# Relative attention rewritten: minimum subtracted on GpSimd, differences transposed, exponential taken from PSUM

**Profiler page.** How to read it: one execution, slowest core, us unless ns; L and a number is a source line. 1 busy time by engine, 2 the same in 40 slices (tenths; PEclk the granted TensorE clock), 3 DMA queues, 4 the chain that set the end, 5 groups by cost and what they waited for, 6 DMA issues and landing times. The chain is left out here.

```text
span 1737.7 us, 29763 instructions
## 1 busy us (share of the span) xinstructions
PE 1337.7 (77%) x8808; PEld 854.6 (49%) x8808; DVE 1050.0 (60%) x3462; ACT 731.9 (42%) x1715; POOL 379.0 (22%) x602
## 2 busy tenths in 40 slices
PE   7898972536898878884371898789995688879998
PEld 5676762433444444453260565356663244345665
DVE  6777756524656656685730665167664677347676
ACT  6788840115656556660020255332221166622221
POOL 4443330651000000001272465300001321010000
PEclk9999985675766777895575699589997589979999
DMA  3000021135654646764024531000002433000001
GB/s 116 1 1 0 1 69 46 25 49 149 201 167 152 194 147 182 199 166 115 8 33 73 144 100 40 11 11 18 18 18 52 108 90 77 3 15 14 18 18 37
DMA packets 143340, 125.53 MB, mean 72 GB/s; under 512 B 12355, under 2 KB 137622, under 8 KB 143222
## 3 DMA queue, kind: packets, MB, share of 16 engines
q1 hardware_dynamic: 137590, 119.91, 24.9%
q0 software_dynamic: 5632, 4.20, 1.8%
HBM read 68.17 MB, written 54.00 MB: 70 GB/s over the span
## 5 line engine op out<-in xcount | busy, mean ns | idle before, releaser
L1816 DVE TENSOR_REDUCE a_nmax<-a_ps_n 128x2 f32<-128x512 f32 (+1 forms) x256 | 150.3, 618 | 76.5 <-PE a_ps_n L1622 40.0
L2130 ACT ACTIVATE f_act_h<-f_ps_a 128x512 f32<-128x512 f32 x136 | 81.2, 597 | 268.0 <-PE f_ps_a L2102 268.0
L2152 DVE SCALAR_TENSOR_TENSOR X<-f_ps_y,f_gate,X 128x128 f32<-128x128 f32 x544 | 153.3, 344 | 44.0 <-PE f_ps_y L2114 42.2
L2114 PEld LDWEIGHTS f_ps_y<-f_w,f_hT 128*128 128x128 f32 x1088 | 143.0, 193 | 73.1 <-issue 60.2
L1750 ACT ACTIVATE a_pT<-a_ps_w 128x512 f32<-128x512 f32 (+1 forms) x256 | 134.1, 545 | 105.7 <-PE a_ps_w L1607 104.3
L1160 ACT ACTIVATE a_prob<-a_sneg,a_nmax 128x256 f32<-128x256 f32 x256 | 116.1, 500 | 104.8 <-DVE a_nmax L1151 98.6
L2114 PE MATMUL f_ps_y<-f_w,f_hT 128*128 128x128 f32 x1088 | 145.2, 277 | 8.6 <-DVE f_hT L2144 8.6
L2102 PE MATMUL f_ps_a<-f_zT,f_w 128*128 128x512 f32 x272 | 142.8, 607 | 0.0
L2103 PE MATMUL f_ps_b<-f_zT,f_w 128*128 128x512 f32 x272 | 141.1, 601 | 0.0
L2144 DVE TENSOR_TENSOR f_hT<-f_ps_b,f_act_h 128x512 f32<-128x512 f32 x136 | 94.1, 692 | 72.2 <-PE f_ps_b L2103 62.9
L1151 DVE CUSTOM_DVE_ANT_0 a_sneg<-a_ps_n,a_shifted 128x256 f32<-128x256 f32 x256 | 97.9, 420 | 65.7 <-PE a_ps_n L954 55.1
(11 more groups left out here) (321 smaller groups left out, 2779.6 us busy)
## 6 DMA issues: line engine op xcount, KB each, us to landing
a_scr<-a_psb SPq DMA_DIRECT2D x64, 514.0 KB, 4.6
a_shifted<-a_scr SPq DMA_DIRECT2D x64, 512.0 KB, 5.6
f_w<-in_experts SPq DMA_DIRECT2D x34, 192.0 KB, 2.4
a_stacks<-a_hi SPq DMA_DIRECT2D x32, 192.0 KB, 2.3
a_qT<-a_stacks SPq DMA_DIRECT2D x32, 192.0 KB, 3.3
a_kT<-a_stacks SPq DMA_DIRECT2D x32, 192.0 KB, 4.1
a_stacks<-a_mid SPq DMA_DIRECT2D x32, 128.0 KB, 1.9
f_wd<-in_W_down SPq DMA_DIRECT2D x4, 512.0 KB
```

The source lines that it names most:

```text
L1816: nc.vector.tensor_reduce(pair_columns(nmax[:, b % 2, it, :], quad, s), scores_bank(b, n)[:, :, 0:keys_of(it)], AX.X, ALU.max, negate=True ...
L2114: mm = nc.tensor.matmul(ps_y[c % 2][:, t, :], hT[:, c % 2, t * P:(t + 1) * P], w[:, k, 2, :], start=True, stop=True)
L2152: added = nc.vector.scalar_tensor_tensor(x, ps_y[c % 2][:, t, :], gate[:, c * CT + t, bass.ds(e + k, 1)], x, ALU.mult, ALU.add)
```

**Starting point.**

| | before |
|---|---|
| median of 3 runs | 1749.72 us (1741.87 to 1752.57) |
| profiled execution, its own time | 1739.41 us |
| its span | 1737.7 us |
| mean granted TensorE clock | 0.809 |
| busy: PE, DVE, ACT, POOL | 77%, 60%, 42%, 22% |
| first and last `sneg` of the stage | 423.1 and 779.4 us |

**Computes.**

```python
q = heads(x @ Wq + bq); k = heads(x @ Wk + bk); val = heads(x @ Wv + bv)   # 16 heads of 8
pos = (_sinusoid_pos_emb(S, D) @ Wp + bp).reshape(S, H, P).transpose(1, 0, 2)
content_score = jnp.einsum('bhsp,bhtp->bhst', q + u, k)
pos_score = _relative_shift(jnp.einsum('bhsp,htp->bhst', q + v, pos))
weights = jax.nn.softmax((content_score + pos_score) / jnp.sqrt(P), axis=-1)
out = jnp.einsum('bhst,bhtp->bhsp', weights, val)
return out.transpose(0, 2, 1, 3).reshape(B, S, D) @ Wo + bo
```

**Change tried.**

`narrow_attention` is replaced by `relative_attention`. GpSimd subtracts the minimum from `sneg` in place, TensorE transposes the difference, and ScalarE takes the exponential of the transposed 128x512 tile from PSUM and writes `pT` itself. The rings grow (`sneg` 4 to 8, `qvT` and `v1` one to two), two of the four stack transposes of a batch pass through `ps_w` rather than `ps_t`, and the position scores run 18 groups ahead instead of 13. All 128 groups are written out as steps of one sequence, with each piece of work at a fixed offset.

```diff
-        def act_prob(act, b, n):
-            for r, h in enumerate(hs):
-                done = nc.scalar.activation(prob[:, n % 4, r, :], sneg[:, n % 4, r, :], ACT.Exp, bias=nmax[:, it, h:h + 1],
-                                            scale=-1.0)
...
-        def dve_pT(dve, b, n):
-            nc.vector.tensor_copy(dst, ps_t[n % 2][:].rearrange("p (r j i) -> p r j i", r=2, j=PER)).then_inc(S["pT"], 1)
...
+        def pool_less(pool, m):
+            quad, it, s, hs = group(m % GROUPS)
+            pool.wait_ge(S["nmax"], m + 1)
+            for r, h in enumerate(hs):
+                of = sneg[:, m % RING_S, r, :]
+                less = nc.gpsimd.tensor_scalar(of, of, nmax[:, it, h:h + 1], None, ALU.subtract)
+            less.then_inc(S["less"], 1)
...
+        def pe_transpose_p(pe, m):
+            pe.wait_ge(S["less"], m + 1)
+            wait_if(pe, S["expd"], m - 1)
+            for r in range(2):
+                for jt in range(PER):
+                    mm = nc.tensor.transpose(ps_t[m % 2][:, (2 * r + jt) * P:(2 * r + jt + 1) * P],
+                                             sneg[:, m % RING_S, r, jt * P:(jt + 1) * P], ident[:])
+            mm.then_inc(S["p_tr"], 1)
...
+        def act_exp(act, m):
+            act.wait_ge(S["p_tr"], m + 1)
+            wait_if(act, S["pv"], QUADS * (b - 1) + quad + 1)
+            nc.scalar.activation(dst, ps_t[m % 2][:].rearrange("p (r j i) -> p r j i", r=2, j=PER), ACT.Exp, scale=-1.0
+                                 ).then_inc(S["expd"], 1)
...
-            LAG, POS = 3, 3
-            TURN_V, PROJECT, TURN_Q, TURN_K = 2, 8, 12, 14
...
+LAG, LEAD = 4, 18
+        NORM, TURN_X, PROJECT = -39, -35, -31
+        STACK_V, TURN_V = -28, -23
+        STACK_Q, TURN_Q, STACK_K, TURN_K = -20, -13, -18, -9
+        VALUES, BACK0, BACK1 = 9, 16, 23
+        STEPS = range(NORM, TOTAL + BACK1 + 6 - GROUPS)
...
+        def pe_transpose_qv(pe, b, h):
+            pe.wait_ge(S["qv3"], PER * b + PER)
+            pe_transpose_stack(ps_wb[h], qv3, h, S["qv_tr"])
```

More of the change, by code:

```diff
@@ L645, in narrow_attention @@
         kT = [sb(f"kT{i}", [P, PAIRS, SEQ], BF16) for i in range(2)]
+        qvT = [sb(f"qvT{i}", [P, PAIRS, SEQ], BF16) for i in range(2)]
+        posT = sb("posT", [P, PAIRS, SEQ], BF16)
         qr = sb("qr", [P, PER, DM])
         kr = sb("kr", [P, PER, DM])
+        vr = sb("vr", [P, PER, DM])
+        qu = sb("qu", [P, PER, DM])
+        qv = sb("qv", [P, PER, DM])
+        posn = sb("posn", [P, PER, DM])
+        psb = sb("psb", [P, 4, QUAD, SEQ + 1])
+        shifted = sb("shifted", [P, PER, HEADS, SEQ])
+        sneg = sb("sneg", [P, RING_S, 2, SEQ])
         nmax = sb("nmax", [P, PER, HEADS])
@@ L653, in narrow_attention @@
         oT = sb("oT", [P, SEQ])
+        scr = nc.dram_tensor(f"{stage}_scr", [BATCH, HEADS, SEQ * (SEQ + 1)], F32)
         ps_x = ps("ps_x", [P, 512])
@@ L671, in narrow_attention @@
[L671 to L697, removed]
@@ new lines, in relative_attention @@
+        ps_wb = [t[:].rearrange("p a i -> p (a i)").bitcast(BF16).rearrange("p (c i) -> p c i", i=SEQ) for t in ps_w]
+        S = semaphores(nc, stage, """stats var vareps rstd xn xn_T xT qkv_mm qkv qv qv_hi qv3 qv_tr qvT_a qvT_b qu q_hi q3 q_tr qT_a qT_b
+            k_hi k3 k_tr kT_a kT_b dve_stack dve_stack_v pool_stack pscores psb written0 written1 written2 written3
+            shifted0 shifted1 shifted2 shifted3 scores nmax less p_tr expd v1 pv oU turned rinv o o_tr oT r x
+            zeroed pos_mm posn pos3 pos_tr prepare posT_a posT_b""")
@@ L708, in slots @@
             return v[:, :, first:first + (n - 1) * step + 1:step, :]
[L710 to L771, removed]
@@ L774, in pe_transpose_x, with rows, half_of, upto @@
-        def pe_transpose_x(pe, b):
[L775 to L780, removed]
+        def rows(s):
+            return slice(SLOT * s, SLOT * s + SLOT)
+        def half_of(t, h):
+            return t[:, h * PAIRS // 2:(h + 1) * PAIRS // 2, :]
+        def upto(b):
+            return min(max(b, 0), BATCH)
@@ new lines, in is_step, with batch_at, pe_transpose_stack @@
+        def is_step(m):
+            return 0 <= m < TOTAL
+        def batch_at(g, offset):
+            b, n = divmod(g - offset, GROUPS)
+            return [b] if n == 0 and 0 <= b < BATCH else []
+        def pe_transpose_stack(bank, t3, h, done):
+            for c in range(PAIRS // 2):
+                for it in range(PER):
+                    r = h * PAIRS // 2 + c
+                    mm = nc.tensor.transpose(bank[:, c, it * P:(it + 1) * P],
+                                             t3[:, it, 2 * r:2 * r + 2, :].rearrange("p h s -> p (h s)"), ident_bf[:])
+            mm.then_inc(done, 1)
@@ new lines, in pe_positions @@
+        def pe_positions(pe):
+            for it in range(PER):
+                nc.tensor.matmul(ps_x[:, it * DM:(it + 1) * DM], embT[:, it * P:(it + 1) * P], wp[:], start=True,
+                                 stop=True).then_inc(S["pos_mm"], 1)
+            pe.wait_ge(S["pos3"], PER)
+            for h in range(2):
+                pe_transpose_stack(ps_tb[h], k3, h, S["pos_tr"])
+        def pe_transpose_x(pe, b):
+            pe.wait_ge(S["xn"], PER * b + PER)
+            if b == 0:
+                pe.wait_ge(S["posn"], PER)
+            wait_if(pe, S["x"], PER * (b - 3))
+            wait_if(pe, S["xT"], b)
@@ new lines, in pe_transpose_qv, with pe_transpose_q, pe_transpose_k, pe_pscores @@
+        def pe_transpose_qv(pe, b, h):
+            pe.wait_ge(S["qv3"], PER * b + PER)
+            pe_transpose_stack(ps_wb[h], qv3, h, S["qv_tr"])
+        def pe_transpose_q(pe, b, h):
+            pe.wait_ge(S["q3"], PER * b + PER)
+            pe_transpose_stack(ps_tb[h], q3, h, S["q_tr"])
+        def pe_transpose_k(pe, b, h):
+            pe.wait_ge(S["k3"], PER * b + PER)
+            pe_transpose_stack(ps_wb[h], k3, h, S["k_tr"])
+        def pe_pscores(pe, m):
+            b, n = divmod(m, GROUPS)
+            quad, it, s, hs = group(n)
+            if n == 0:
+                pe.wait_ge(S["qvT_a"], b + 1)
+                pe.wait_ge(S["qvT_b"], b + 1)
+            wait_if(pe, S["psb"], m - 1)
+            for r, h in enumerate(hs):
+                mm = nc.tensor.matmul(ps_w[s][:, r, :], qvT[b % 2][rows(s), h // 2, it * P:(it + 1) * P], posT[rows(s), h // 2, :],
+                                      start=True, stop=True)
+            mm.then_inc(S["pscores"], 1)
@@ L944, in pe_scores @@
+        def pe_scores(pe, m):
+            b, n = divmod(m, GROUPS)
             quad, it, s, hs = group(n)
@@ L1057, in pe_turn_back, with pe_transpose_o, pe_output @@
             mm.then_inc(S["turned"], 1)
+        def pe_transpose_o(pe, b):
+            pe.wait_ge(S["o"], 2 * b + 2)
+            for it in range(PER):
+                mm = nc.tensor.transpose(ps_x[:, it * P:(it + 1) * P], o[:, it, :], ident[:])
+            mm.then_inc(S["o_tr"], 1)
+        def pe_output(pe, b):
+            pe.wait_ge(S["oT"], b + 1)
+            for it in range(PER):
+                out = ps_x[:, SEQ + it * P:SEQ + (it + 1) * P]
+                nc.tensor.matmul(out, oT[:, it * P:(it + 1) * P], wo[:], start=True, stop=False)
+                mm = nc.tensor.matmul(out, ones[:], bo[:], start=False, stop=True)
+            mm.then_inc(S["r"], 1)
@@ new lines, in tensor_program, with bank_t, bank_w @@
+        def tensor_program(pe):
+            pe_positions(pe)
+            in_t = {h: (S["posT_" + "ab"[h]], 1) for h in range(2)}
+            in_w = {}
+            def bank_t(g, h):
+                last = min(g - LAG - 1, TOTAL - 1)
+                last -= (last - h) % 2
+                wait_if(pe, S["expd"], last + 1)
+                if h in in_t:
+                    pe.wait_ge(*in_t.pop(h))
+            def bank_w(g, h):
+                last = min(g + LEAD - 1, TOTAL - 1)
+                last -= (last - h) % 2
+                wait_if(pe, S["psb"], last + 1)
+                if h in in_w:
+                    pe.wait_ge(*in_w.pop(h))
+            for g in STEPS:
+                if is_step(g):
+                    pe_scores(pe, g)
+                for h in range(2):
+                    for b in batch_at(g, PROJECT + h):
+                        bank_t(g, h)
+                        pe_project(pe, b, h)
+                        in_t[h] = (S["qkv"], PER * b + h + 1)
+                    for b in batch_at(g, TURN_V + h):
+                        bank_w(g, h)
+                        pe_transpose_qv(pe, b, h)
+                        in_w[h] = (S["qvT_" + "ab"[h]], b + 1)
+                    for b in batch_at(g, TURN_Q + h):
+                        bank_t(g, h)
+                        pe_transpose_q(pe, b, h)
+                        in_t[h] = (S["qT_" + "ab"[h]], b + 1)
+                    for b in batch_at(g, TURN_K + h):
+                        bank_w(g, h)
+                        pe_transpose_k(pe, b, h)
+                        in_w[h] = (S["kT_" + "ab"[h]], b + 1)
```

(231 more changed lines are left out.)

636 lines of the change are left out of this document (105 added, 531 removed).

**Estimate beforehand.** The prediction took TensorE and the waits in its fixed order to bound relative attention. Fewer gaps and a clock near 0.85 would save 2128 x 0.024 = 51 us, opening and end about equal: 1699 us predicted, range 1665 to 1733.

**After the run.** New time over old: 0.950, so faster.

The changed kernel takes 1660.28 us (median of 4 runs, 1658.23 to 1663.26) against 1748.4 us: ratio 0.950, 95% interval 0.947 to 0.953. The profiled executions have spans of 1737.7 and 1661.5 us, 76 us apart, since the one of the kernel before took 1739.41 us, 9 us less than its median, and the other 1663.26 us, 3 us more.

A forecast was written before the change was run, and what follows sets the result against it.

The forecast's parts named there:

- TensorE and the waits in its fixed order bound the stage: Steady stretch of relative attention: TensorE busy 269 of 320 us at clock 0.75, no other engine past 65%, DMA at 0.59.
- None of the removed work is on the path by itself; what counts is that TensorE waits less, by more banks, rings and longer lags: Relative attention: VectorE's 0.69 us copies and ScalarE's 0.50 us exponentials save nothing themselves; fewer TensorE gaps also raise its clock.
- A clock near 0.85 and 0.157 us a matmul, 51 us saved: Relative attention on TensorE: from 0.181 us a matmul at clock 0.75, 2128 matmuls x 0.024 us = 51 us saved.
- the prediction's own sum from DMA: Steady stretch: the same bytes at the opening's 229 GB/s take 246 us instead of 320, permitting 0.139 us a matmul.
- GpSimd takes 0.8 to 1.3 us of a group: Relative attention: two GpSimd subtractions of 128x256 together take 0.8 to 1.3 us of a group's 2.6 us.
- GpSimd at 345 us sets the pace, for about 1765 us: Counter-case: subtractions of 1.3 us or more, 256 with the splitting of k, need 345 us; chance of over 1% slower 0.07.
- Opening and end stay about equal: Before and behind the steady part of relative attention: about no change in time.

**Why the prediction was right in direction and too small.**

The main cause of the measured 88 us is TensorE's granted clock in relative attention. Between the first and the last `sneg` TensorE's busy time fell by 74 us, from 299.6 us for 1964 matmuls to 225.6 us for 1925, with the clock up from 0.76 to 0.93, and its idle time by 16 us, from 57.1 to 41.5 us. Scaled by the two clocks, the 299.6 us would be 245 us, so as an estimate the clock explains 55 of the 74 us, and the 39 fewer matmuls, at 0.15 us each, another 6. That the clock moves the time was shown in both directions. With 288 useless matmuls filled into the gaps of the old order, loop written out, the kernel took 1696.3 us instead of 1736.2 us, at a clock of 0.91 in the steady stretch. With one wait of about 4 us added per batch to the changed kernel it took 1702.6 us instead of 1660.3 us, and the clock stood at 0.50, its lower level of 1.2 GHz, behind the gap. That it was the loss of gaps that raised the clock in the changed kernel is not shown. With the softmax's old path in the new order TensorE stood idle 60.1 us, more than before, and the clock was 0.89: it fell nearly as often as before and was back sooner. The Trainium skill, "TensorE: Matmul & The Clock Gate", section "HAM oscillation", describes DMA waits between bursts of matmuls that let the clock fall, so that the next burst starts slow. The trace agrees, here for a wait on GpSimd: it shows 0.50 in the 5 us behind a 4.15 us gap. It also shows the clock fall behind shorter gaps: behind one of 1.45 us in the kernel before it went from 1.00 to 0.59 in the next 4 us and to 0.50 in the 4 us after.

- **TensorE and the waits in its fixed order bound the stage: right for the kernel before.** The gain came on TensorE, 74 us of it in busy time: at the low clock TensorE only looks busy (84% before and after). What bounds the changed kernel is open.
- **None of the removed work is on the path by itself; what counts is that TensorE waits less, by more banks, rings and longer lags: right in part.** With the softmax's path changed alone, in the old written-out order, the kernel took 1680.6 us; with the new order and the old path it took 1687.5 us; both together 1660.3 us, the written-out kernel 1736.2 us. The parts are worth 56, 49 and 76 us, so they overlap, and the path, to which the prediction gave nothing by itself, is the larger. It is the path that took waiting away: TensorE's idle time in the stage fell from 57.1 to 32.4 us with it and the loop written out. Its wait for the engine that writes `pT`, ahead of the stack transposes, fell from 12.1 us, up to 3.3 us at a time, to 2.0 us. Banks, rings and lags took none: idle time stayed at 60.1 us where it was 57.1 us, with 23.9 us of it now ahead of the stack transposes through `ps_w`, and they brought their gain in busy time. Why the two overlap is open.
- **A clock near 0.85 and 0.157 us a matmul, 51 us saved: the step that failed.** The term for the clock was too small. A clock of 0.85 makes 0.134 us busy out of 0.152 us (an estimate, 0.152 x 0.75/0.85), which left 0.006 us for idle time in the forecast 0.024 us. Measured were a clock of 0.93, 0.036 us less busy time a matmul and 0.007 us less idle time, together 0.043 us and 91 us of the stage by the same sum. So the idle term was sized right and the busy term at half. The clock stayed at 1.00 for 120 us on end, from 460 to 580 us, and at 0.87 to 0.96 in the three stretches of 40 us behind them. The pace of 0.138 us is the 0.139 us that the prediction's own sum from DMA allowed, which is worth 89 us; the lower end of its range stopped at 85 us. DMA moved 239 GB/s through the steady stretch, where that sum had 229.
- **GpSimd takes 0.8 to 1.3 us of a group: too low.** It takes two times 0.93 us, 1.86 us. This did no harm: with one of the two subtractions moved to VectorE the kernel took 1656.3 us instead of 1660.3 us. The new group takes 2.10 us (266.7 us over 127 groups), so the margin was 0.24 us less the splitting of k, far thinner than the prediction had it.
- **GpSimd at 345 us sets the pace, for about 1765 us: did not come, and its price was wrong.** The groups took 356.3 us before, so a pace of 345 us would not have made the kernel slower.
- **Opening and end stay about equal: missed by 13.4 us.** The first `sneg` came 5.7 us later, and 7.7 us more were lost behind the last one. That is why 89.6 us saved between them are 76.2 us of the span.
- **Not in the prediction: the loop.** Writing it out alone brought 12 us (ratio 0.993, 0.988 to 0.997). The trace before shows a gap of 5.12 us on TensorE in the third step behind the jump back, with the clock at 0.50 after it; that the jump makes the gap is likely by its place, not shown.

**What to carry to other kernels.**

Where TensorE looks busy but the clock row is below 1.00, price the gaps in its order at more than their length, and take the busy time at the high clock as the floor. Forecast busy time and idle time apart: one part of this change took mostly the one, the other part the other, and their gains did not add. A cheap test is to fill the gaps with matmuls that nobody reads: if the kernel gets faster, the clock is the lever, though the test does not tell whether the gap or the kind of work held it down. An engine that is busy 92% is not for that reason the pace.

**What the runs showed of the hardware.**

- The time of one and the same program goes roughly with its clock. The written-out kernel's runs went from 1721.2 us at a mean clock of 0.818 to 1746.8 us at 0.809, with one of 1742.5 us at 0.806 between; the kernel with the new path and the old order from 1661.7 us at 0.847 to 1686.2 us at 0.833. The runs of the changed kernel lie within 5.0 us, and those of the kernel with the new order and the old path within 4.3 us, though TensorE is idle as long there as before. So here it is the kernels in the new order that scatter less, by four runs each; the cause is not known.
- The clock did not come back at once in a dense stretch: with the new path and the old order TensorE was busy 38.3 of 40 us and the clock was 0.57, and in the following 40 us, busy 35.6 us, 0.96. In the kernel before it was 0.50 for 28 us (504 to 532 us), busy 26.8 of them. Why it took so long was not tried.
- A subtraction of a value per partition, 128x256 in float32, took 0.93 us on GpSimd and 0.36 us on VectorE, 2.6 times less. The Trainium skill, "GPSIMD Engine Reference", section "Elementwise — side-by-side cycle accounting", has GpSimd about half as fast as VectorE in an add of two tensors; the measured ratio of this one-input operation is larger, and it decides here. Times on GpSimd are rough in the profile.
- The position scores' writes to DRAM took 4.6 us from issue to landing before and 8.0 us after, as DMA's share of the steady stretch rose from 0.59 to 0.83, and ScalarE began to wait for them (13.1 us in 240). Reads took 5.6 and 5.3 us.
